# Sharing the edge rows that are not gathered between ScalarE and VectorE by row, with VectorE's copies set between its running maxima

## The edit

The 512 rows of the last four columns are one list. GpSimd takes 22 columns in layer 0 and 22, 21, 22 by slot in layer 1. VectorE copies from there up to row 272 (layer 0: 144 rows a chunk) or 280 (layer 1: 152, 280, 152), ScalarE the rest: 240 and 232 rows instead of 256. VectorE copies the rows of the next chunk, a 25th of them rounded up (6, 7 or 12) behind each maximum; behind a maximum the addresses of the following batch are loaded first, and then the batch whose addresses are there is copied. One-hots are made for the next chunk, in three parts ahead of columns 0, 4 and 8, and the histogram's addition comes at the head of the chunk.

```diff
-POOL_COLUMNS = [[22, 22, 23], [22, 22, 22]]
-WORDS = 2
-FROM = T - 2 * WORDS
-DVE_WORD, ACT_WORD = range(WORDS)
+POOL_COLUMNS = [[22, 22, 22], [22, 21, 22]]
+PICKS = 4
+FROM = T - PICKS
...
-HOTS_LAST, HISTOGRAM_LAST = 3, 5
+HOT_PARTS = [(0, 9), (9, 17), (17, 25)]
...
+def batches(first, last, size):
+    return [(at, min(size, last - at)) for at in range(first, last, size)]
...
-                s.by_act, s.by_dve = ([len(halves(tg, w)) for tg in s.tg] for w in (ACT_WORD, DVE_WORD))
+                s.act_from = ACT_FROM[layer]
+                s.dve_from = [(tg - FROM) * P for tg in s.tg]
...
-        def pick(engine, copy, c, word, which):
...
-                    ready.append(loaded(*batches[b + 2]))
+        def addresses(engine, c, at, n):
+            registers = [engine.alloc_register(f"address{next(serial)}") for _ in range(n)]
+            engine.load(registers, picks[0:1, c, at:at + n])
+            return [engine.snap(r, donate=True, min_val=feat_at, max_val=feat_at + 4 * (N - 1),
+                                guaranteed_mod_val=0, out_of_modulus=4) for r in registers]
+        def copies(copy, c, at, ready):
+            for n, address in enumerate(ready):
+                ins = copy(pick_t[:, c, at + n:at + n + 1], feat_bytes[:, bass.ds(address - feat_at, 4)].bitcast(F32))
             return ins
...
-                if ph.by_act[c]:
-                    wait_slot(sp, ph.picked_by_act, turns(ph.by_act, i - 1, c))
-                    apart(sp)
-                if ph.by_dve[c]:
-                    wait_slot(sp, ph.picked_by_dve, turns(ph.by_dve, i - 1, c))
-                    apart(sp)
+                wait_slot(sp, ph.picked_by_act, k - RING + 1)
+                wait_slot(sp, ph.picked_by_dve, k - RING + 1)
+                apart(sp)
                 with nc.allow_non_contiguous_dma(reason="the addresses of a column onto one partition"):
-                    sp.dma_start(picks[:, c, :].rearrange("o (t p) -> o t p", t=2 * WORDS),
-                                 pick_table[:, bass.ds(2 * WORDS * k, 2 * WORDS)].rearrange("p t -> t p")).then_inc(ph.picks_loaded[c], 16)
+                    sp.dma_start(picks[:, c, :].rearrange("o (t p) -> o t p", t=PICKS),
+                                 pick_table[:, bass.ds(PICKS * k, PICKS)].rearrange("p t -> t p")).then_inc(ph.picks_loaded[c], 16)
...
-                        if layer == 0 and not (last and c == LAST):
+                        if layer == 0:
                             histogram(k)
...
                         for g, (t, n) in enumerate(QUADS):
-                            if one_by_one and layer == 0 and g == HISTOGRAM_LAST:
-                                histogram(k)
...
-                                if u == max(tg, FROM + 2 * ACT_WORD):
-                                    pe.wait_ge(ph.picked_by_act, turns(ph.by_act, i, c))
-                                if u == tg and ph.by_dve[c]:
-                                    pe.wait_ge(ph.picked_by_dve, turns(ph.by_dve, i, c))
+                                if u == tg:
+                                    pe.wait_ge(ph.picked_by_dve, k + 1)
+                                if u == FROM + ph.act_from // P:
+                                    pe.wait_ge(ph.picked_by_act, k + 1)
                                 mm = pe.matmul(to[:, (u - t) * D:(u - t + 1) * D],
                                                pick_t[:, c, (u - FROM) * P:(u - FROM + 1) * P], w_msgs[layer][:, :],
                                                start=False, stop=(u == t + n - 1))
...
-                        if ph.by_act[c]:
-                            wait_slot(act, ph.msg_ready, NQ * (k - RING + 1))
-                            act.wait_ge(ph.picks_loaded[c], 16 * (i + 1))
-                            apart(act)
-                            pick(act, act.copy, c, ACT_WORD, halves(ph.tg[c], ACT_WORD)).then_inc(ph.picked_by_act, 1)
+                        wait_slot(act, ph.msg_ready, NQ * (k - RING + 1))
+                        act.wait_ge(ph.picks_loaded[c], 16 * (i + 1))
+                        apart(act)
+                        parts = batches(ph.act_from, PICKS * P, LOADED)
+                        ready = [addresses(act, c, *part) for part in parts[:2]]
+                        for n, (at, _) in enumerate(parts):
+                            ins = copies(act.copy, c, at, ready.pop(0))
+                            if n + 2 < len(parts):
+                                ready.append(addresses(act, c, *parts[n + 2]))
+                        ins.then_inc(ph.picked_by_act, 1)
...
-                def one_hots(k):
-                    wait_slot(dve, hist_done, k)
+                def one_hots(k, first, last):
                     dve.tensor_tensor(
-                        hot_p, iota_bank[:, 0:NP].unsqueeze(1).to_broadcast([P, T, NP]),
-                        node_p[:, bass.ds(T * k, T)].unsqueeze(2).to_broadcast([P, T, NP]), ALU.is_equal)
-                    dve.tensor_tensor(
-                        hot_j, iota_bank[:, 0:NODES].unsqueeze(1).to_broadcast([P, T, NODES]),
-                        node_j[:, bass.ds(T * k, T)].unsqueeze(2).to_broadcast([P, T, NODES]), ALU.is_equal
-                    ).then_inc(hot_made, 1)
+                        hot_p[:, first:last, :], iota_bank[:, 0:NP].unsqueeze(1).to_broadcast([P, last - first, NP]),
+                        node_p[:, bass.ds(T * k + first, last - first)].unsqueeze(2).to_broadcast([P, last - first, NP]),
+                        ALU.is_equal)
+                    ins = dve.tensor_tensor(
+                        hot_j[:, first:last, :], iota_bank[:, 0:NODES].unsqueeze(1).to_broadcast([P, last - first, NODES]),
+                        node_j[:, bass.ds(T * k + first, last - first)].unsqueeze(2).to_broadcast([P, last - first, NODES]),
+                        ALU.is_equal)
+                    if last == T:
+                        ins.then_inc(hot_made, 1)
+                def picks_of(c):
+                    return batches(ph.dve_from[c], ph.act_from, -(-(ph.act_from - ph.dve_from[c]) // T))
+                def ahead_of_the_first():
+                    if layer == 0:
+                        for part in HOT_PARTS:
+                            one_hots(0, *part)
+                    dve.wait_ge(ph.picks_loaded[0], 16)
+                    apart(dve)
+                    for at, n in picks_of(0):
+                        ins = copies(dve.tensor_copy, 0, at, addresses(dve, 0, at, n))
+                    ins.then_inc(ph.picked_by_dve, 1)
                 def step(i, slots=RING, last=False):
                     for c in range(slots):
                         k = RING * i + c
-                        hots_at = HOTS_LAST if last and c == LAST else 0
+                        more = not (last and c == LAST)
+                        nxt, turn_of_next = ((c + 1) % RING, i + (c + 1) // RING)
+                        parts = picks_of(nxt) if more else []
                         dve.wait_ge(ph.pen_ready, k + 1)
                         wait_slot(dve, ph.stored[c], 16 * i)
+                        if more:
+                            dve.wait_ge(ph.picks_loaded[nxt], 16 * (turn_of_next + 1))
+                            apart(dve)
+                        ready = [addresses(dve, nxt, *part) for part in parts[:1]]
                         for t in range(T):
                             g, s = t // 4, t % 4
-                            if layer == 0 and t == 4 * hots_at:
-                                one_hots(k)
-                            if t == 0 and ph.by_dve[c]:
-                                dve.wait_ge(ph.picks_loaded[c], 16 * (i + 1))
-                                apart(dve)
-                                which = halves(ph.tg[c], DVE_WORD)
-                                pick(dve, dve.tensor_copy, c, DVE_WORD, which).then_inc(ph.picked_by_dve, 1)
+                            if layer == 0 and t == 0:
+                                dve.wait_ge(hist_done, k + 1)
+                                dve.tensor_tensor(hist[:, :], hist[:, :], spare_bank[0:NP, 0:NODES], ALU.add
+                                                  ).then_inc(hist_added, 1)
+                            if layer == 0 and more and s == 0 and g < len(HOT_PARTS):
+                                one_hots(k + 1, *HOT_PARTS[g])
                             if s == 0:
                                 dve.wait_ge(ph.msg_ready, NQ * k + g + 1)
                             wait_slot(dve, ph.columns, T * k + t)
@@ -1035,12 +1045,15 @@
                                 out=run[:, c, t * D:(t + 1) * D], in0=was, scalar=pen[:, c, t:t + 1],
                                 in1=bank[BANK_OF[g]][:, s * D:(s + 1) * D], op0=ALU.add, op1=ALU.max
                             ).then_inc(ph.columns, 1)
-                        if layer == 0:
-                            dve.wait_ge(hist_done, k + 1)
```

(30 more changed lines are left out.)

## The computation

```python
def _egnn_conv(x, src, dst, edge_attr, W_msg, W_edge, W_root, b):
    msg = x[src] @ W_msg + edge_attr @ W_edge
    agg = jax.ops.segment_max(msg, dst, num_segments=x.shape[0])
    agg = jnp.where(jnp.isneginf(agg), 0.0, agg)
    return agg + x @ W_root + b

h = jnp.maximum(_layernorm(x, axis=-1), 0.0)
c1 = leaky_relu(_egnn_conv(h, src, dst, edge_attr, W1_msg, W1_edge, W1_root, b1))
c2 = leaky_relu(_egnn_conv(c1, src, dst, edge_attr, W2_msg, W2_edge, W2_root, b2))
out = x + c2
```

## Baseline

| | before |
|---|---|
| median of three runs | 7,679.55 us |
| the profiled execution, its time | 7,676.54 us |
| its span | 7,674.8 us |
| ScalarE busy | 6,533.6 us (85%) |
| GpSimd busy | 5,470.7 us (71%) |
| VectorE busy | 4,772.7 us (62%) |
| TensorE matmuls busy | 3,937.7 us (51%) |
| chain that ended last: ScalarE, waits for nothing shown ("issue"), ScalarE's sequencer, GpSimd, VectorE | 61%, 13%, 9%, 6%, 6% |

### One profiled run, no edit

The page is one execution under the profiler, slowest core; times in us unless marked ns, Lnnn a source line. Parts: engine busy times, 40 slices in busy tenths (PEclk is TensorE's granted clock), DMA queues, the critical chain, the costliest instruction groups (busy, mean ns, idle before and its releaser), DMA issues.

```text
span 7674.8 us, 163386 instructions
## 1 busy us (share of the span) xinstructions
PE 3937.7 (51%) x13800; PEld 2628.7 (34%) x13800; DVE 4772.7 (62%) x33848; ACT 6533.6 (85%) x65142; POOL 5470.7 (71%) x5795
## 2 busy tenths in 40 slices
PE   5555555555555555555644445454445454545443
PEld 4333333333333333333532223332323232323233
DVE  6777766667666766677446655555555555555553
ACT  5898988988989888889579888888888888888882
POOL 5777777777777777777477777777677777677765
PEclk9676777777767677676566666666666666666665
DMA  3333333333333333333233333333333333333333
GB/s 114 101 93 101 96 98 100 91 99 100 91 100 93 98 100 95 96 99 92 73 83 101 101 101 93 101 93 99 90 98 97 92 99 90 98 90 99 90 94 89
DMA packets 438444, 734.32 MB, mean 96 GB/s; under 512 B 268129, under 2 KB 281013, under 8 KB 405189
## 3 DMA queue, kind: packets, MB, share of 16 engines
q0 software_dynamic: 183840, 282.75, 17.7%
q1 hardware_dynamic: 243592, 423.22, 17.1%
q10 hardware_dynamic: 9756, 17.95, 0.7%
HBM read 401.44 MB, written 322.05 MB: 94 GB/s over the span
## 4 chain that ended last, share of the span: by engine, by line
ACT 61%; issue 13%; ACTq 9%; POOL 6%; DVE 6%; PE 3%; DVEq 1%; DMA 1%; POOLq 0%; SPq 0%
ACT pick_t L285 59%; ACTq L276 9%; POOL rows L445 4%; DVE pick_t L285 3%; POOL node_in L477 2%; DVE run L1034 2%; ACT attr_t L772 1%; DVEq L276 1%; PE bank L606 1%; DVE hot L1008 1%; PE bank L609 1%; PE bank L522 1%; ACT attr_t L774 0%; ACT attr_t L775 0%; PE bank L616 0%
## 5 line engine op out<-in xcount | busy, mean ns | idle before, releaser
L285 ACT COPY pick_t<-feat_t 96x1 f32 x64000 | 6212.1, 187 | 698.8 <-issue 650.7
L445 POOL DMA_INDIRECT rows<-msg_table,ids x5541 | 5240.4, 946 | 1956.9 <-issue 1675.5
L606 PE MATMUL bank<-w_blocks,attr_t 128*128 128x384 f32 (+1 forms) x3500 | 1849.4, 619 | 2063.6 <-DVE run L1034 1640.7
L285 DVE COPY pick_t<-feat_t 96x1 f32 x26752 | 1905.5, 141 | 1452.4 <-issue 1444.6
L1034 DVE SCALAR_TENSOR_TENSOR run<-run,pen,bank 128x96 f32<-128x96 f32 x6250 | 1965.4, 314 | 995.2 <-PE bank L616 512.4
L606 PEld LDWEIGHTS bank<-w_blocks,attr_t 128*128 128x128 f32 (+1 forms) x3500 | 822.6, 256 | 2629.1 <-DVE run L1034 1789.4
L609 PE MATMUL bank<-rows,ident 128*128 128x384 f32 (+2 forms) x3000 | 1425.7, 564 | 0.0
L609 PEld LDWEIGHTS bank<-rows,ident 128*128 128x128 f32 x3000 | 741.9, 247 | 615.5 <-issue 392.4
L567 PE MATMUL spare_bank<-hot 128*125 128x100 bf16 x3125 | 363.0, 308 | 984.1 <-DVE hot L1008 984.1
L567 PEld LDWEIGHTS spare_bank<-hot 128*125 128x125 bf16 x3125 | 342.6, 228 | 1028.8 <-DVE hot L1008 1028.8
L616 PE MATMUL bank<-w_msg,pick_t 96*128 96x96 f32 x1418 | 354.0, 352 | 503.1 <-ACT pick_t L285 503.1
(11 more groups left out here) (98 smaller groups left out, 941.9 us busy)
## 6 DMA issues: line engine op xcount, KB each, us to landing
run_rows<-run SPq DMA_DIRECT2D x248, 1200.0 KB
attr<-in_edge_attr SPq DMA_DIRECT2D x250, 400.0 KB, 4.7
rows<-msg_table,ids POOLq DMA_INDIRECT x5541, 2.5
msg_table<-msg_out ACTq DMA_DIRECT2D x40, 234.4 KB
out<-msg_out ACTq DMA_DIRECT2D x20, 234.4 KB
rows<-in_x SPq DMA_DIRECT2D x20, 210.0 KB
msg_out<-in_x SPq DMA_DIRECT2D x20, 210.0 KB
ids<-in_src SPq DMA_DIRECT2D x250, 12.5 KB
```

What stands on the lines that cost most here:

```text
L285: ins = copy(pick_t[:, c, to:to + 1], feat_bytes[:, bass.ds(address - feat_at, 4)].bitcast(F32))
L445: pool.indirect_dma_start(out=rows[:, c, t * D:(t + 1) * D], out_offset=None, in_=table, in_offset=bass.IndirectOffsetOnAxis(ap=ids[:, c, ...
L606: pe.matmul(to, attr_t[0:n * DE, c, g * P:(g + 1) * P], w_blocks[layer][0:n * DE, 0:n * D], start=True, stop=False)
```

## Expected

ScalarE was taken to set the pace of 250 chunks, GpSimd close behind and VectorE joining in layer 0. Saving 125 x 0.9 + 125 x 1.8, about 340 us, less a little for filling and draining, gave 7,360 us (7,230 to 7,560).

## Timing with the edit

New time over old: 1.4038, so slower.

| | before | after |
|---|---|---|
| median | 7,680.27 us (7,671.68 to 7,683.21, four runs) | 10,782.03 us (10,780.1 to 10,784.56, four runs) |
| ratio | | 1.4038, 95% interval 1.4018 to 1.4058 |
| span of the profiled execution | 7,674.8 us | 10,779.7 us |
| ScalarE / GpSimd / VectorE busy | 85% / 71% / 62% | 57% / 50% / 51% |

A forecast was written before the change was run, and what follows sets the result against it.

The forecast's parts named there:

- the price of an address load: VectorE's batches: 0.30 us of address loading before eight copies; no cost if hidden, 0.109 us a row with copying if not.
- The loads were to hide behind the maxima: VectorE, between maxima: with address loading hidden, a chunk needs some 27 us in layer 0, about 24 us in layer 1.
- The named danger: VectorE's serial stream leaves loads unhidden: 32 us a chunk in layer 0, 31.5 in layer 1; about 8,340 us; slower: 0.10.
- the work that was counted: ScalarE loses 16 rows a chunk (layer 0), 24 (layer 1), falling to 27.3 and 27.1 us; GpSimd to 27.3 and 26.8.
- 0.7 us of the 28.0: Layer 0 chunk: taken as 28.0 us, above the engines' 27.3 us, because three engines so close will not interlock perfectly.
- no limit: VectorE in layer 1: at 195 rows a chunk on average it needs about 24 us and does not set the pace.
- the balance: Edge passes: ScalarE, GpSimd and VectorE near one pace in layer 0; chunks of 28.0 and 27.6 us, 7,360 us in all.

## Afterwards

### Why the prediction was wrong

**The main cause.** The change cut VectorE's rows into batches of six (layer 0) and seven (two chunks of three in layer 1), so that half of its address loads begin off a multiple of four words. Such a load takes about 0.22 us a word, as if the words were read one by one: 1.40 us for six and 1.62 us for seven, where eight that begin on a multiple of four take 0.594 us. In layer 0 the 24 loads of a chunk take 12 x 0.80 + 12 x 1.40 = 26.4 us of VectorE's instruction stream, and the chunk went from 28.9 to 40.7 us. With only the cuts between the batches moved to multiples of four, the same kernel took 7,464.8 us, 0.973 of the time before, in place of 10,782 us. With the batches kept and only the loads widened to whole groups of four, it took 8,124.7 us, so that 2,657 of the 3,102 us lost came back. In the kernel before, moving the table of addresses by two words and nothing else raised the time from 7,673 to 17,484 us.

**The step that failed: the price of an address load.** The prediction put the loads at nothing (hidden behind the maxima), and where it priced them it took the pause between VectorE's batches in the timeline before: 0.30 us for eight addresses. That pause is only what shows. The sequencer's own record of the load is 0.594 us; it runs while the engine works off the copies already handed to it, and the pause is the part that is left over. The price was then taken as good for any batch, at so much a row. It depends on where the load begins: twelve addresses from a multiple of four took 0.85 us, six from two words beyond one took 1.40 us.

**The loads were to hide behind the maxima.** Of loads this long little can. In two steps with loads of 0.80 and 1.40 us, 1.61 of the 2.20 us show as pauses (0.46 and 1.15 us). The two steps take 2.95 us, which leaves about 0.37 us a step of VectorE's stream for issuing six copies and the maximum. The engine's own work in two steps, six copies and a maximum each, is about 1.5 us (0.45 + 0.30 us, twice). The longer of the two sums, stream or work, sets the pace. With the same 0.37 us, loads of 0.59 us make a step of 0.96 us, and 0.92 us was measured in a plain step. Loads of 0.59 and 0.34 us in turn make 1.67 us for two steps, and 1.60 us was measured, with one pause of 0.19 us left: such loads do hide nearly whole, as forecast.

**The named danger was the right one, at a fifth of its size.** The prediction had loads that are not hidden as the strongest way to a slower kernel, with 8,340 us (660 us lost, where 3,102 were lost), because it counted 0.109 us a row, the pace of aligned batches of eight. Six rows with their maximum cost 1.47 us on the average of two steps, of which 1.10 us are the load.

**What held.** ScalarE and GpSimd did lose the work that was counted, and their copies and gathers kept their times (187 ns; 944 to 948 ns). With the loads aligned, the layer 0 chunk was forecast at 28.0 us and measured 27.8 us; that is partly luck, since 0.7 us of the 28.0 were added by judgement, and VectorE, not ScalarE, leads the chain of that kernel (56%, with 23% "issue" and 15% of its sequencer; ScalarE 0%). Layer 1 was forecast at 27.6 us and measured 28.4 us. The prediction reckoned there with 195 rows a chunk on average and called VectorE no limit, but the chunk during which it copies 280 rows takes 33.5 us even with aligned loads. (Its two figures for VectorE in layer 1, 24 and 31.5 us, are also each some 1.5 us above what its own prices give: 195 x 0.071 + 8.7 = 22.5 and 195 x 0.109 + 8.7 = 30.0 us. The miss does not rest on that.) So the balance was nearly right, 7,465 us with aligned loads against 7,360 us; the price of one instruction of the stream was not.

**A figure for register loads.** The Trainium skill, "Runtime: NRT & Kernel Launch", section "Instruction fetch mechanics", gives about 200 ns per register for register loads, even in bulk; it speaks of loads from HBM at launch. The loads that begin off a multiple of four come near it, at 0.22 us a word (the difference of 1.841 us for eight and 1.404 us for six, halved). The aligned loads from on-chip memory do not: 0.594 us for eight is 0.074 us an address, and there the measurement decides.

**Left open.** Why the place of the words decides was not shown; the runs show only the durations. Of the chunk's time outside its steps (some 5 us in the changed kernel, some 7 us with the widened loads) the one-hots account for most of the difference, and the rest was not traced. What the order between the maxima and the new shares are each worth of the 2.7% was not separated.

### What to carry to other kernels

When work is recut into other batch sizes, look at the sequencer's own instructions in the trace, with their durations, and not at the engine's idle time alone: a register load that hides today shows only its remainder. Keep the start of a register load on a multiple of four words, and cut batches by that rather than by an even share; eight and four in turn beat six and six by 3,300 us here. Where the batches can't move, reading a few words too many can pay: eight aligned words took 0.59 us, six of them from two words further 1.40 us. And add up an engine's stream (loads and issue) beside its work: the longer of the two sets the pace.

### What the runs showed of the hardware

- A load of registers from on-chip memory took 0.34 us for 4 words, 0.59 us for 8 and 0.85 us for 12 on VectorE when it began on a multiple of four words; 1.40 us for 6, 1.62 us for 7 and 1.84 us for 8 when it did not. ScalarE's took 0.54 us for 8 and 1.75 us for 8 that began two words off.
- A load of seven that begins one, two or three words beyond a multiple of four holds a whole aligned group, and still most loads of seven took 1.62 us (the median of the 20 shown): the start decided, not what lay within. Six from a multiple of four took 0.80 us, near an estimate of 0.09 us, one group (0.25 us) and two words by themselves (0.44 us).
- Between maxima a load took the same 0.594 us as between copies; with it a step took 0.92 us, which leaves no room for a wait for the maximum ahead of it.
